# Moving the quantisation of a weight matrix and the splitting of hidden values from VectorE to GpSimd

### What is the reference?

```python
def quantize0(w):                       # first FFN
    gamma = mean(abs(w)); return clip(round(w / (gamma + 1e-8)), -1, 1)
def quantize1(w):                       # second FFN
    return sign(w) * (abs(w) >= 0.7 * mean(abs(w)))

x = x + attention0(layernorm(x))        # 16 heads of 16, 4 KV heads, full softmax over 1024 keys
h = layernorm(x)
x = x + (sigmoid(h @ q0(w1).T) * (h @ q0(w2).T)) @ q0(w3).T          # inner width 704
x = x + attention1(layernorm(x))        # 32 heads of 64, 8 KV heads, causal, window of 32 keys back
h = layernorm(x)
x = x + gelu(h @ q1(w1).T + b1) @ q1(w2).T + b2                      # inner width 1024
```

### What does the change do?

The second FFN's second weight matrix (`raw5` to `u2`) is no longer quantised by VectorE but by GpSimd, in four pieces of 512 columns with three operations each and a semaphore `ustep` of its own. The first two pieces stand ahead of GpSimd's splits of group 0, the third behind `weight_low(3)`, the fourth behind the splits of group 1. These splits of group 1 also move from VectorE to GpSimd, four of them between `rotate(3)` and `rotate(4)`, two behind `rotate(4)`. TensorE waits for `u2` only ahead of the last down product.

```diff
--- before.py
+++ after.py
@@ -238,6 +238,7 @@
         qstep = sem("qstep")
         less_done = sem("less_done")
         u_done = sem("u_done")
+        ustep = sem("ustep")
         warm_zeroed = sem("warm_zeroed")
         q_zeroed = sem("q_zeroed")
         k_filled = sem("k_filled")
@@ -457,7 +458,7 @@
 
         def split_hidden(e, layer, g, f):
 
-            engine = pool if (layer, g) == (0, 0) else dve
+            engine = pool if layer == 0 else dve
             a, b = columns(layer, g)
             n = up_index(layer, g, f)
             size = FC0[f] if layer == 0 else P
@@ -917,7 +918,7 @@
                 if f == 0:
                     e.wait_ge(lo2_done, 2 + t + 1)
                 if n == 0:
-                    e.wait_ge(u_done, U_PIECES)
+                    e.wait_ge(u_done, U_PIECES // 2)
                     e.wait_ge(pj_read, NPJ)
                     e.wait_ge(tr_moved, NPJ)
                 if n >= len(UP1_BANKS):
@@ -931,6 +932,8 @@
             def down1(t):
                 a, b = columns(1, t)
                 e.wait_ge(sT_done, NU)
+                if t == 0:
+                    e.wait_ge(ustep, 3 * (U_PIECES // 2))
                 for f in range(NF1):
                     e.wait_ge(hlo_done, up_index(1, t, f) + 1)
                     for part, hs in enumerate((hhi, hlo)):
@@ -1592,16 +1595,15 @@
 
             def ternary(n):
 
-                w, part = divmod(n, U_PIECES // 2)
-                cols = slice(part * 2 * KC * F1 // U_PIECES, (part + 1) * 2 * KC * F1 // U_PIECES)
-                raw = (raw4, raw5)[w][:, cols]
+                cols = slice(n * 2 * KC * F1 // U_PIECES, (n + 1) * 2 * KC * F1 // U_PIECES)
+                raw = raw4[:, cols]
                 if n == 0:
                     e.wait_ge(thr_done, THR_OPS)
                 else:
                     e.wait_ge(u_done, n)
-                dve.tensor_scalar(less16[:], raw, thr[:, 1, 3 + w:4 + w], None, ALU.is_le).then_inc(less_done, 1)
+                dve.tensor_scalar(less16[:], raw, thr[:, 1, 3:4], None, ALU.is_le).then_inc(less_done, 1)
                 e.wait_ge(less_done, n + 1)
-                dve.scalar_tensor_tensor((u1, u2)[w][:].rearrange("p k f -> p (k f)")[:, cols], raw, thr[:, 0, 3 + w:4 + w],
+                dve.scalar_tensor_tensor(u1[:].rearrange("p k f -> p (k f)")[:, cols], raw, thr[:, 0, 3:4],
                                          less16[:], ALU.is_ge, ALU.subtract).then_inc(u_done, 1)
 
             def after_down1(t):
@@ -1683,21 +1685,17 @@
             after_down0(0)
             ln_norm(e, 2, 0)
             after_down0(1)
-            ternary(4)
             move_low(0)
             ln_norm(e, 2, 2)
-            ternary(5)
             empty(50)
             move_low(2)
 
             rope(0)
-            ternary(6)
             empty(51)
             rope(1)
             after_out0(1)
             rope(2)
             ln_norm(e, 1, 1)
-            ternary(7)
             split_low(e, 0, 1)
             rope(3)
             hidden(1, 0)
@@ -1705,12 +1703,8 @@
             rope(4)
             hidden(1, 2)
             hidden(1, 3)
-            for n in range(4):
-                split_hidden(e, 0, 1, n)
             hidden(1, 4)
             hidden(1, 5)
-            split_hidden(e, 0, 1, 4)
-            split_hidden(e, 0, 1, 5)
             turn_max(0)
             after_down0(2)
             rope(5)
@@ -1808,6 +1802,20 @@
                 e.wait_ge(qstep, 3 * n + 2)
                 pool.tensor_tensor(q, q, less, ALU.subtract).then_inc(qstep, 1)
 
+            def ternary_down1(n):
+
+                cols = slice(n * 2 * KC * F1 // U_PIECES, (n + 1) * 2 * KC * F1 // U_PIECES)
+                raw, less = raw5[:, cols], work16[:, 0:2 * KC * F1 // U_PIECES]
+                q = u2[:].rearrange("p k f -> p (k f)")[:, cols]
+                if n:
+                    e.wait_ge(ustep, 3 * n)
+                else:
+                    e.wait_ge(qstep, 3 * 4)
+                pool.tensor_scalar(q, raw, thr[:, 0, 4:5], None, ALU.is_ge).then_inc(ustep, 1)
+                pool.tensor_scalar(less, raw, thr[:, 1, 4:5], None, ALU.is_le).then_inc(ustep, 1)
+                e.wait_ge(ustep, 3 * n + 2)
+                pool.tensor_tensor(q, q, less, ALU.subtract).then_inc(ustep, 1)
+
             def zero_values():
 
                 e.wait_ge(qkv_ready, NK)
@@ -1840,11 +1848,14 @@
             ln_pow(e, 1, 0)
             ln_pow(e, 1, 2)
             weight_low(e, 2)
+            ternary_down1(0)
+            ternary_down1(1)
             for n in range(6):
                 split_hidden(e, 0, 0, n)
             ln_pow(e, 2, 0)
             ln_pow(e, 2, 2)
             weight_low(e, 3)
+            ternary_down1(2)
 
             rotate(0)
             weight_low(e, 4)
@@ -1853,7 +1864,12 @@
             rotate(2)
             weight_low(e, 5)
             rotate(3)
+            for n in range(4):
+                split_hidden(e, 0, 1, n)
             rotate(4)
+            for n in range(4, 6):
+                split_hidden(e, 0, 1, n)
+            ternary_down1(3)
             ln_pow(e, 2, 1)
             minus_max(e, pool, 0)
             rotate(5)
```

### What does the profiler show before the change?

The page is one execution under the profiler, slowest core; times in us unless marked ns, Lnnn a source line. Parts: engine busy times, 40 slices in busy tenths (PEclk is TensorE's granted clock), DMA queues, the critical chain, the costliest instruction groups (busy, mean ns, idle before and its releaser), DMA issues.

```text
span 202.7 us, 4487 instructions; the slowest of 8 cores (200.9 to 202.7 us)
## 1 busy us (share of the span) xinstructions
PE 178.0 (88%) x1672; PEld 105.8 (52%) x1672; DVE 164.5 (81%) x352; ACT 102.2 (50%) x236; POOL 107.7 (53%) x105
## 2 busy tenths in 40 slices
PE   7398787999999999759999699599899987999794
PEld 2155752444454544325556355266554766888571
DVE  6567979978796964995787999987999999894675
ACT  2035799779988772615764633232423241525540
POOL 5253620089999999550452638750647665533110
PEclk9958999999999999976999999969999999999999
DMA  4649999997000000000000000220000120000001
GB/s 108 202 122 252 299 289 325 333 276 222 3 0 3 2 0 3 0 0 3 0 3 0 2 3 0 45 51 13 13 3 0 34 49 13 3 0 3 0 0 52
DMA packets 13684, 13.83 MB, mean 68 GB/s; under 512 B 5632, under 2 KB 12000, under 8 KB 13408
## 3 DMA queue, kind: packets, MB, share of 16 engines
q1 hardware_dynamic: 12960, 13.03, 23.1%
q10 hardware_dynamic: 704, 0.52, 1.2%
HBM read 12.24 MB, written 0.26 MB: 62 GB/s over the span
## 4 chain that ended last, share of the span: by engine, by line
PE 37%; DVE 30%; issue 8%; ACT 5%; POOL 4%; ACTq 0%; DVEq 0%; POOLq 0%
PE psum L723 7%; PE psum L710 6%; PE psum L670 5%; PE psum L755 4%; DVE xn L359 3%; PE psum L904 3%; ACT area L1212 3%; PE psum L788 2%; DVE mneg L1415 2%; DVE area L1543 2%; DVE area L1565 2%; DVE area L1563 2%; DVE mneg L1486 2%; PE psum L729 2%; DVE area L1538 2%
## 5 line engine op out<-in xcount | busy, mean ns | idle before, releaser
L1212 ACT ACTIVATE area<-psum 128x320 f32<-128x320 f32 (+1 forms) x96 | 42.2, 496 | 18.2 <-PE psum L710 16.6
L1486 DVE TENSOR_REDUCE mneg<-psum 128x1 f16<-128x1024 f32 x31 | 37.1, 1221 | 10.4 <-PE psum L670 10.4
L710 PE MATMUL psum<-area 128*128 128x320 f16 (+1 forms) x96 | 28.7, 338 | 1.1 <-ACT area L1212 0.7
L723 PE MATMUL psum<-area 128*32 128x160 f32 (+1 forms) x512 | 23.2, 301 | 0.3 <-DVE thr L1428 0.3
L670 PE MATMUL psum<-area 128*128 128x512 f16 x62 | 19.0, 388 | 2.5 <-DVE mneg L1486 2.3
L1822 POOL TENSOR_TENSOR area<-area 128x512 f32<-128x512 f32 (+1 forms) x11 | 14.3, 1300 | 9.1 <-DVE area L1543 9.1
L723 PEld LDWEIGHTS psum<-area 128*32 128x32 f32 x512 | 13.1, 112 | 10.0 <-issue 6.5
L710 PEld LDWEIGHTS psum<-area 128*128 128x128 f16 x96 | 9.1, 98 | 16.9 <-ACT area L1212 9.3
L1805 POOL TENSOR_SCALAR t<-area,thr 128x1408 f16<-128x1408 f32 (+2 forms) x4 | 12.1, 3032 | 9.6 <-DVE thr L1428 9.5
L348 POOL TENSOR_SCALAR rstd<-mv 128x1 f32<-128x1 f32 (+2 forms) x12 | 2.8, 234 | 26.5 <-DVE mv L341 26.5
L904 PE MATMUL psum<-wo_s,area 128*128 128x256 f32 x64 | 15.1, 381 | 0.2 <-ACT area L1257 0.2
(11 more groups left out here) (142 smaller groups left out, 418.0 us busy)
## 6 DMA issues: line engine op xcount, KB each, us to landing
area<-f1w SPq DMA_DIRECT2D x2, 1024.0 KB, 15.0
wq_s<-wq SPq DMA_DIRECT2D x1, 2048.0 KB, 12.8
wo_s<-wo SPq DMA_DIRECT2D x1, 2048.0 KB, 18.9
area<-w SPq DMA_DIRECT2D x2, 704.0 KB, 8.0
area<-x_in SPq DMA_DIRECT2D x4, 256.0 KB, 7.4
area<-vals SPq DMA_DIRECT2D x32, 32.0 KB, 1.9
area<-w SPq DMA_DIRECT2D x1, 640.0 KB, 10.7
wk_s<-wk SPq DMA_DIRECT2D x1, 512.0 KB, 8.4
```

What stands on the lines that cost most here:

```text
L710: MM(bank(score_bank(step, part))[:, 0:heads * group_size(step)], KT[:, j, kt * P:(kt + 1) * P], q, start=True, stop=True).then_inc(st_rea ...
L723: last = MM(psum[QD * h:QD * h + QD, 7, 0:n], V0[:, kt, GJ[r][1], :], prob0[:, step % PR, h * n:(h + 1) * n], start=(kt == 0), stop=(kt == ...
L1212: act.activation(prob0[:, step % PR, part * n:(part + 1) * n], bank(score_bank(step, part))[:, 0:n], ACT.Exp, scale=float(D0) ** -0.5).the ...
L1486: dve.tensor_reduce(mneg[:, which:which + 1], psum[:, b:b + 2, :], AX.XY, ALU.max, negate=True).then_inc(max_done, 1)
```

### What were the times without the change?

| | |
|---|---|
| median of 3 runs | 203.65 us (203.48 to 204.79) |
| the profiled execution's own time | 204.5 us |
| its span (slowest core; all cores) | 202.7 us (200.9 to 202.7) |
| mean granted TensorE clock of the cores | 0.958 to 0.966 |
| busy: TensorE / VectorE / ScalarE / GpSimd | 178.0 / 164.5 / 102.2 / 107.7 us |
| chain that ended last, by engine | TensorE 37%, VectorE 30%, issue 8%, ScalarE 5%, GpSimd 4% |

### What happened to the run time?

The edit cost 0.99% of the run time.

The change made the kernel slower: 206.1 us, the middle one of three runs (205.75 to 206.9), beside 204.1 us for the kernel before (the middle of four); the ratio is 1.0099, with a 95% interval of 1.0053 to 1.0144. That is 2.0 us more, where 2.5 us less had been forecast.

The account below looks back on a forecast made before the run. VectorE was taken as the engine others wait for. The up product 2.5 us sooner, perhaps 1 us from splits, less 1 to 1.5 us given back, left 2.5: 203.65 - 2.5 = 201.1 us, between 199.5 and 203.3.

Parts of the forecast that it names:

- VectorE's last quantising piece and its splits hold up the second group: Second group's up product: without VectorE's fourth piece it begins near 128.9 us instead of 131.4, 2.5 us sooner.
- The 1 us that the splits were to save: Before the down product: dropping the splits from VectorE saves perhaps 1 us more, since GpSimd does them more slowly.
- a piece takes GpSimd 4.3 us: Quantising on GpSimd: by columns 4.0 us for a piece of 512, with a fixed part 4.3 us.
- The way that was named to the other side: GpSimd's pieces take 6 us beside a busy VectorE, later work queues: 205.5 us; slower by over 1% given 0.08.
- the first two removed pieces buy nothing: 32-row tile: removing two pieces from VectorE gains nearly nothing; its normalisation waits for GpSimd's power at 113.5 us either way.
- the third piece fits before the first rotation: GpSimd's list: the third piece, 4.3 us, was to fit in ahead of the first rotation.
- the fourth piece gives back 1 to 1.5 us: GpSimd's power: piece runs from near 136 to 140.5 us, variance ready near 139; 1 to 1.5 us of gain lost.

### Why was the prediction wrong?

**The main cause.** Moving the work won 4.5 us; four costs of 6.7 us, all inside one stage of 36 us, took more than that back. They come from two of the pieces that GpSimd was given: VectorE had to wait for them, and TensorE's clock fell behind the waits. The stage runs from VectorE's normalisation of the 32-row tile to its second transpose of scores behind tile 1's normalisation, so that the cores' different starts drop out. It took 33.47 us before, 28.95 us with the change and all four costs removed, and 35.6 to 35.7 us on seven of eight cores with the change as made. The fourth piece leaves the sum only by being left out of the work, not by being placed better:

| part of the stage | us | shown by |
|---|---|---|
| change without its costs | 28.95 | first and third piece made to wait for VectorE, fourth left out |
| third piece holds up the normalisation of 32 rows | +1.57 | 30.52 on a core without a clock fall, only the fourth piece left out |
| TensorE's clock falls behind that wait | +1.63 | 32.15 instead of 30.52 on cores with the fall |
| fourth piece holds up the power for tile 1 | +2.46 | 32.98 on the core without falls, change as made |
| clock falls behind that wait | +1.0 | 32.44 to 32.50 instead of 31.44 to 31.53, third piece waiting |
| sum | 35.6 | 35.59 to 35.70 measured |

So 4.5 us won and 6.7 us lost: 2.2 us, beside 2.0 us measured in the kernel's time (206.1 and 204.1 us).

**Step: VectorE's last quantising piece and its splits hold up the second group.** Right of the piece, not of the splits. Without them VectorE takes the low half 0.4 us after ScalarE's cast begins (3.3 us before) and TensorE goes to the up product without its 2.27 us of idle time. With all four costs gone the up product begins 2.9 us sooner than before; 2.5 had been forecast. The 1 us that the splits were to save isn't there: from the last up matmul to the first down one TensorE took 1.48 us before and 1.48 after. The gross gain is 4.5 us instead of 3.5 all the same, because the up product itself became 1.6 us shorter (6.74 to 5.14 us). No run tests that by itself, but the clock fits: before the change it fell behind the 2.27 us of idle time (0.58 of full speed from 132 to 136 us), afterwards it didn't, and 5.14 us is also what the up product took with the splits put back on VectorE. So 1.6 us of the gain is a clock fall that went away, which the prediction had not counted: luck.

**Step: a piece takes GpSimd 4.3 us.** Right: its three operations take 1.57, 1.59 and 1.15 us, 4.35 to 4.4 us with the gaps. The way that was named to the other side, pieces of 6 us beside a busy VectorE, is not how it came, near as its 205.5 us is to the outcome: GpSimd was hardly slowed, VectorE was.

**Step: the first two removed pieces buy nothing since the normalisation of 32 rows waits for GpSimd's power either way, and the third piece fits before the first rotation.** This is the step that failed first. The start of the normalisation was judged, and rightly (113.55 us before, 113.65 after, in each case on the slowest core), but not its length. It took 2.2 us for 256 columns before the change, where a like one for 128 rows at another place takes 0.41 us: `weight_low(3)`, 2.1 us of GpSimd's work on an attention weight, ran beside it, and it ended just behind that. The sign that VectorE waits for GpSimd operations stood in the trace of before. Behind `weight_low(3)` the third piece now follows with no gap, and the normalisation took 3.71 us. When the third piece alone was made to wait until the normalisation was done, the kernel took 203.5 us instead of 206.3, and the normalisation 2.14 us. That is 2.7 us of the miss, by the ratios.

**Step: the fourth piece gives back 1 to 1.5 us.** The mechanism was right and its size wrong. The piece was expected from 136 to 140.5 us, with the variance near 139; it ran from 139.8 to 144.2 us, with the variance there at 141.84. So it had a lead of 2 us over the variance and not of 3. GpSimd had no gap from 129.5 us to its end: three rotations, the 2.1 us of `weight_low(5)` and six splits of 0.7 us each stood ahead of the piece. The prediction doesn't say how it came to 136 us, so which of them it had too short is open. The piece's last 2.3 us ran while the variance was waiting, VectorE idled for 1.96 us, and the normalisation then took 1.13 us, where it took 0.72 with the piece left out (0.95 before the change). By the stage the two cost 2.46 us. Leaving the piece out brought the kernel to 203.1 us.

**Left out of the sum: TensorE's clock.** The prediction moved stages by the times of waits alone. But each of the two new waits of TensorE, 2.3 and 3.0 us, was followed by a fall to the lower of the two clocks, 0.59 and 0.57 of full speed on average over the 4 us behind. The projection of 1.4 us took 2.6, the scores of 1.08 us took 1.93. Together 2.7 us of the stage, more than the change lost; against them stands the one fall of before that is gone, 1.6 us, so that the clock cost about 1.1 us net. One core had the same waits without the falls, and took 200.9 us; the others took 202.4 to 205.1. With idle matmuls put into the two waits all eight cores had the short stage, 33.0 us. The kernel's time fell by only 0.9 us in that run, to 205.3, which is not clear of noise; in the profiled execution the slowest core was late already when it entered the stage, and why the cores of that run as a whole gained less than their stage did stays open.

The Trainium skill, "TensorE: Matmul & The Clock Gate", section "HAM oscillation — how this bites in real kernels", says that waits between bursts of matmuls (there, of about 3 to 5 us for DMA) throttle the array again, so that the next burst starts cold. The trace agrees in kind, and at shorter waits: both bursts behind the new waits of 2.3 and 3.0 us ran at the lower clock on seven of eight cores.

**Also missed: the pair of normalisations at 87 us.** They took 2.47 us before, and with a piece right behind `weight_low(2)` 3.23 us on most cores and 4.40 on some. Of five profiles of kernels with the change three had such cores, and in each of the three one of them was the slowest of the eight, which sets the time. With the first piece made to wait as well, the kernel took 202.4 us instead of 203.5, 0.9% below the kernel before the change, with no work removed.

**What does not explain it.** The splits on GpSimd aren't the mistake by themselves: with these put back on VectorE the kernel took 205.3 us, since the fourth piece then ran beside them and the twelve operations took 5.8 us instead of 3.3.

### What carries over to other kernels?

When work moves to an engine that another one can wait for, look at the operations that will run beside it and not only at its place in its own list: an operation that already takes five times its usual length marks the spot where a neighbour holds it up, and a second neighbour put straight behind the first lengthens it again; one wait for the signal of the held-up operation cured that here. Where a change lengthens an idle time of TensorE by a microsecond, price the burst behind it at the lower clock as well, and look for the falls that the kernel before already has: one that goes away is part of the gain. And price a late operation together with what is late ahead of it, on the slowest core.

### What did the runs show of the hardware?

**A waiting VectorE operation can be passed over by the next GpSimd operation.** The kernel after, timeline of core 2 and then of core 3, two normalisations as one row of VectorE:

```profile
86.85 2.11 POOL L533 TENSOR_TENSOR wq_s<-wv_s,wq_s 128x1024 f16<-128x1024 f32 x1
86.96 4.41 DVE L360 TENSOR_SCALAR xn<-x,mv,rstd 128x256 f32<-128x256 f32 x2
...
88.95 1.57 POOL L1814 TENSOR_SCALAR u<-area,thr 128x512 f16<-128x512 f32 x1
90.52 1.59 POOL L1815 TENSOR_SCALAR work<-area,thr 128x512 f16<-128x512 f32 x1
```

```profile
85.65 2.11 POOL L533 TENSOR_TENSOR wq_s<-wv_s,wq_s 128x1024 f16<-128x1024 f32 x1
85.76 3.24 DVE L360 TENSOR_SCALAR xn<-x,mv,rstd 128x256 f32<-128x256 f32 x2
...
87.76 1.71 POOL L1814 TENSOR_SCALAR u<-area,thr 128x512 f16<-128x512 f32 x1
```

On core 2 the first normalisation of the pair lasted 3.72 us and ended 0.15 us behind the piece's first operation. On core 3 it lasted 2.34 us and ended 0.34 us behind `weight_low`, while the piece's first operation took 1.71 us instead of 1.57. The second took 0.8 and 1.0 us. The cores run one program, so which engine goes first there is not fixed: 4.40 us came on one core of eight in this execution, and on none to three in others. At 113 us it was not open: the normalisation of 32 rows took 3.69 to 3.71 us on every core of every kernel in which a piece followed with no gap.

The Trainium skill, "SBUF — State Buffer", section "Who interferes with whom", says that a GpSimd operation and a VectorE operation that uses both of its ports lock each other out for the whole instruction, and that the one that issues first goes first. The trace agrees with the lockout (2.2 us, until `weight_low` ended). By order of start alone, VectorE, waiting since 113.65 us, would have gone ahead of a GpSimd operation that began at 115.64; it did not, on any core.

**The clock falls behind equal waits on some cores only.** Each count is of the eight cores of one execution. Behind an idle time of 2.30 us it fell on seven cores in the kernel after and with the fourth piece left out, and on five with the splits put back. Behind 2.99 us it fell on seven in the kernel after and on all eight in both runs in which the third piece waits and the fourth is there. Behind the 2.27 us before the change it fell on all eight. Behind 1.37 us (before) and 1.64 us (splits put back) it fell on none. The moment differs as well: behind one and the same wait of 2.99 us, the scores took 1.93 us on five cores and 1.37 to 1.45 us on three.
